# Trunk and mixture of experts joined in one program block with one PSUM tensor, and the expert weight ring entered one piece earlier

**Profiler page.** How to read it: one execution, slowest core, us unless ns; L and a number is a source line. 1 busy time by engine, 2 the same in 40 slices (tenths; PEclk the granted TensorE clock), 3 DMA queues, 4 the chain that set the end, 5 groups by cost and what they waited for, 6 DMA issues and landing times.

```text
span 443.4 us, 7662 instructions; the slowest of 8 cores (436.4 to 443.4 us)
## 1 busy us (share of the span) xinstructions
PE 336.9 (76%) x3254; PEld 183.1 (41%) x3254; DVE 179.5 (40%) x325; ACT 135.3 (31%) x219; POOL 7.8 (2%) x30
## 2 busy tenths in 40 slices
PE   3999989989987988969999658466456666547563
PEld 3996668866655566636433112111012111111121
DVE  2627898577849941233645211121112211121221
ACT  3565656795747843342111000000000000000000
POOL 2000000010010000010000000000000000000000
PEclk9989999999997588886999965856766865885689
DMA  7997553666999269489599999999999999999992
GB/s 187 342 340 252 172 187 123 205 211 239 322 327 346 96 200 309 163 250 319 170 302 336 340 347 344 345 333 356 316 333 348 341 344 336 341 343 334 340 343 67
DMA packets 20475, 124.69 MB, mean 281 GB/s; under 512 B 3110, under 2 KB 4470, under 8 KB 5850
## 3 DMA queue, kind: packets, MB, share of 16 engines
q1 hardware_dynamic: 20442, 124.20, 83.4%
HBM read 123.99 MB, written 0.20 MB: 280 GB/s over the span
## 4 chain that ended last, share of the span: by engine, by line
DMA 45%; PE 9%; DVE 0%; issue 0%; SPq 0%; ACT 0%
DMA ring<-in_moe_gate 23%; DMA ring<-in_moe_down 15%; DMA ring<-in_moe_up 7%; PE moe_gu L1203 4%; PE moe_ob L135 2%; PE moe_yb L1203 1%; PE moe_fb L1226 1%; SPq L1133 0%; PE moe_gu L1187 0%; PE moe_yb L1172 0%; PE moe_fb L1289 0%; PE moe_rb L1166 0%; DVE once L1380 0%; PE moe_gu L1257 0%; ACT scatter L1301 0%
## 5 line engine op out<-in xcount | busy, mean ns | idle before, releaser
L1203 PE MATMUL moe_gu<-ring,xe 128*32 128x512 f32 x496 | 87.0, 781 | 44.7 <-DMA ring<-in_moe_gate 33.7
L1380 DVE STREAM_TRANSPOSE once<-moe_gu 128x512 f32<-128x512 f32 x32 | 22.9, 716 | 121.6 <-PE moe_gu L1203 121.4
L1317 ACT ACTIVATE sg<-moe_fb 128x96 f32<-128x96 f32 x32 | 8.0, 250 | 180.4 <-PE moe_fb L1226 180.4
L1203 PEld LDWEIGHTS moe_gu<-ring,xe 128*32 128x32 f32 x496 | 13.8, 123 | 81.5 <-issue 67.5
L1386 DVE STREAM_TRANSPOSE once<-moe_gu 128x512 f32<-128x512 f32 x32 | 22.9, 717 | 44.8 <-PE moe_gu L1203 44.7
L516 PE MATMUL trunk_big<-w,ctxT 128*128 128x512 f32 (+1 forms) x144 | 39.7, 424 | 0.1
L1203 PE MATMUL moe_yb<-ring,xs 128*32 128x512 f32 x128 | 19.5, 684 | 15.5 <-DMA ring<-in_moe_down 14.5
L516 PEld LDWEIGHTS trunk_big<-w,ctxT 128*128 128x128 f32 (+1 forms) x144 | 26.5, 191 | 11.1 <-issue 4.5
L1226 PEld LDWEIGHTS moe_fb<-once,both 128*32 128x32 f32 x512 | 18.5, 138 | 27.7 <-issue 26.3
L260 ACT ACTIVATE work<-trunk_big 128x1200 f32<-128x1200 f32 x16 | 18.7, 1171 | 26.2 <-PE trunk_big L252 26.2
L1203 PE MATMUL moe_rb<-ring,xs 128*32 128x512 f32 x96 | 17.5, 808 | 11.2 <-DMA ring<-in_moe_down 9.2
(11 more groups left out here) (212 smaller groups left out, 431.7 us busy)
## 6 DMA issues: line engine op xcount, KB each, us to landing
ring<-in_moe_gate SPq DMA_DIRECT2D x31, 1024.0 KB, 32.6
ring<-in_moe_up SPq DMA_DIRECT2D x31, 1024.0 KB, 32.8
ring<-in_moe_down SPq DMA_DIRECT2D x31, 1024.0 KB, 32.6
ring<-in_ffn SPq DMA_DIRECT2D x12, 1024.0 KB, 7.7
ring<-in_kv SPq DMA_DIRECT2D x3, 1024.0 KB, 11.0
ring<-in_wq SPq DMA_DIRECT2D x2, 1024.0 KB, 9.3
ring<-in_wo SPq DMA_DIRECT2D x2, 1024.0 KB, 12.4
ring<-in_ctx SPq DMA_DIRECT2D x4, 361.0 KB, 8.5
```

What stands on the lines that cost most here:

```text
L1203: last = nc.tensor.matmul(bank[t * ST:(t + 1) * ST, :], operand(t), w[:, t * BANK:(t + 1) * BANK], start=start, stop=stop)
L1380: nc.vector.transpose(parts[:, 2 * (p % 2), :], gu[:, 2 * p % 3, :]).then_inc(gate_out, 1)
```

**Timings so far.**

- time, median of 3 runs: 446.04 us (445.32 to 447.42)
- time of the profiled execution: 445.38 us
- its span on the slowest core: 443.4 us (cores: 436.4 to 443.4)
- PE busy: 336.9 us (76%)
- DVE busy: 179.5 us (40%)
- ACT busy: 135.3 us (31%)
- DMA: 124.69 MB, mean 281 GB/s
- mean granted TensorE clock: 0.823

**Task.**

```python
x = x + tanh(g_xattn[0]) * attention0(layernorm(x), ctx)      # 16 heads of 32
x = x + tanh(g_ffn[0])   * ternary_ffn(layernorm(x))          # 512 -> 2048 -> 512, quantised
x = x + tanh(g_xattn[1]) * attention1(layernorm(x), ctx, ctx) # temperature of each head from a small MLP
x = x + tanh(g_ffn[1])   * mixture(layernorm(x))

def mixture(x):                       # 8 experts, each takes its k = 100 // 8 * 2 = 24 best rows
    logits = einsum('bsd,ed->bse', x, gate_w)
    affinity = transpose(softmax(logits), (0, 2, 1))
    gating, idx = top_k(affinity, k)
    x_in = x[bidx, idx]
    h = silu(einsum('bekd,eid->beki', x_in, w_gate)) * einsum('bekd,eid->beki', x_in, w_up)   # i = 2048
    x_e = einsum('beki,edi->bekd', h, w_down)
    return zeros_like(x).at[bidx, idx].add(gating[..., None] * x_e)
```

**Patch.** Both stages now return five functions, one per engine, and one block runs on each engine the trunk's function and then the mixture's. Nothing lies between them but semaphores: no barrier, no clearing; all semaphores belong to one owner and are cleared once, at the end. The 8 PSUM banks are one tensor for both stages. GpSimd gets two new waits on the trunk's semaphores, since it writes where the trunk's data lies.

The pieces that go to the two places used once are 1 and 2 instead of 0 and 1. Piece 0 takes the first ring slot, so the first load of the mixture's loop (piece 26) waits for one product instead of three. Piece 1 now lies where `parts` is written, so the transposes of the first product wait for two products instead of one, and `gated` is cleared after three products instead of two. In front of the routing TensorE runs 10 idle matmuls instead of 6, in another bank.

The diff without its changes of indentation:

```diff
-NSLOT, TRUNK_SLOTS, ONCE = len(MOE_SLOTS), 19, 2
+NSLOT, TRUNK_SLOTS, ONCE = len(MOE_SLOTS), 19, (1, 2)
...
 def trunk_stage(nc, S, A):
-    with ExitStack() as ctx:
-        m = Mem(nc, ctx, "trunk")
+    m = S.m.part("trunk")
...
-        big = m.ps("big", [P, 8, BANK])
+    big = S.big
...
-                        S.load_expert_piece(sp, k + ONCE)
+                S.load_expert_piece(sp, k if k < ONCE[0] else k + len(ONCE))
...
                 sp.wait_ge(T1.turned_mm, DC * ROUNDS)
-                S.load_expert_piece(sp, 0)
+        S.load_expert_piece(sp, ONCE[0])
                 expert_pieces(20, 21, own_slots=False)
                 sp.wait_ge(T1.pv_mm, DC * ROUNDS)
-                S.load_expert_piece(sp, 1)
+        S.load_expert_piece(sp, ONCE[1])
...
 def mixture_stage(nc, S, A, out):
-    with ExitStack() as ctx:
-        m = Mem(nc, ctx, "moe")
-        sb, ps, sem = S.late, m.ps, m.sem
+    sb, sem = S.late, S.m.part("moe").sem
...
-        gu = ps("gu", [P, 3, BANK])
-        fb = ps("fb", [P, 2, BANK])
-        yb, ob, rb = (ps(n, [P, BANK]) for n in ("yb", "ob", "rb"))
+    gu, fb = S.big[:, 0:3, :], S.big[:, 3:5, :]
+    yb, ob, rb = (S.big[:, k, :] for k in (5, 6, 7))
...
-                for n in range(NSLOT + ONCE, NPIECES - 1):
-                    sp.wait_ge(w_used, n - NSLOT + 1)
+        for n in range(NSLOT + len(ONCE), NPIECES - 1):
+            sp.wait_ge(w_used, 1 if n == NSLOT + len(ONCE) else n - NSLOT + 1)
                     S.load_expert_piece(sp, n)
...
+    def gpsimd(pool):
+        pool.wait_ge(S.second.parts_ready, 2)
                 nc.gpsimd.memset(upto, 1.0).then_inc(pool_own, 1)
...
+        pool.wait_ge(S.second.pv_mm, DC * ROUNDS)
                 nc.gpsimd.iota(slot[:], [[1, CAP]], base=1, channel_multiplier=0,
...
-                pool.wait_ge(w_used, 2)
+        pool.wait_ge(w_used, ONCE[1] + 1)
                 nc.gpsimd.memset(gated, 0.0).then_inc(zeros_done, 1)
...
-                keep_busy(nc, S, ob, 6)
+        keep_busy(nc, S, rb, 10)
                 pe.wait_ge(xs_ready, 1)
...
                 def gate_leaves(n, p):
-                    dve.wait_ge(w_used, n + 1)
+            dve.wait_ge(w_used, max(n, ONCE[0]) + 1)
...
+        def ring_turn(n):
+            turn, at = divmod(n - len(ONCE) if n > ONCE[-1] else n, NSLOT)
+            return turn, MOE_SLOTS[at]
...
+        S.m, S.big = m, m.ps("big", [P, 8, BANK])
+        trunk, mixture = trunk_stage(nc, S, A), mixture_stage(nc, S, A, out)
+
+        with nc.Block() as block:
+
+            @block.sync
+            def _(sp):
+                trunk.sync(sp)
+                mixture.sync(sp)
...
+            @block.vector
+            def _(dve):
+                trunk.vector(dve)
+                mixture.vector(dve)
```

More of the change, by code:

```diff
@@ L1 @@
+from collections import namedtuple
 from contextlib import ExitStack
@@ L129 @@
     pass
+Programs = namedtuple("Programs", "sync gpsimd tensor scalar vector")
 def keep_busy(nc, S, bank, count):
@@ new lines, in trunk_stage @@
+    w_high, w_rest, ctx_high, ctx_rest, kv_mm, k_act, k_dve, v_act = (
+        sem(n) for n in ("w_high", "w_rest", "ctx_high", "ctx_rest", "kv_mm", "k_act", "k_dve", "v_act"))
+    abs_act, abs_dve, part_sum, sum_out, rounded, tern_ready = (sem(n) for n in ("abs_act", "abs_dve", "part_sum", "sum_out", "rounded", "tern_ready"))
+    var_ready, std_ready = sem("var_ready"), sem("std_ready")
+    norms = [Norm(nc, S, turn, var_ready, std_ready) for turn in range(3)]
+    Q = Queries(nc, S, m)
+    score0_mm, max0_ready, first_sum_mm = sem("score0_mm"), sem("max0_ready"), sem("first_sum_mm")
@@ new lines, in trunk_stage, with piece, arrived @@
+    first_set, first_sum_bank = big[:, 0:HPC, :], big[:, 4, :]
+    tops0, y0 = big[:, 5, :], big[:, 5, :]
+    def piece(kind, n):
+        return S.ring[TURN[kind, n][0]]
+    def arrived(kind, n):
+        slot, turn = TURN[kind, n]
+        return S.ring_in[slot], 16 * (turn + 1)
+    T0 = Turned(nc, S, m, "at0", 0, KT0, VT0, S.QM, big[:, 0:4, :], [big[:, 4, :]], y0, piece("wo", 0), arrived("wo", 0))
+    T1 = Turned(nc, S, m, "at1", 1, KT1, VT1, S.QMs, big[:, 0:4, :], [big[:, 4, :], big[:, 5, :]], big[:, 6, :], piece("wo", 1), arrived("wo", 1))
@@ new lines, in trunk_stage, with squared, head_banks @@
+    SETS = NE_BUF = 4
+    mb, tops1 = big[:, 5, :], big[:, 6, :]
+    SQUARES_ACT = [h for h in range(NH) if h % 3 == 2]
+    def squared(n):
+        on_act = sum(h <= n for h in SQUARES_ACT)
+        return (square_act, on_act) if n in SQUARES_ACT else (square_dve, n + 1 - on_act)
+    def head_banks(h):
+        return big[:, 2 * (h % SETS):2 * (h % SETS) + 2, :]
+    W_BEFORE = [0, DC, DC + 2, DC + 4]
+    halves = slice(0, PIECE // 2), slice(PIECE // 2, PIECE)
+    quarters = [slice(i * D, (i + 1) * D) for i in range(DC)]
@@ new lines, in tensor, with unit, sum_partitions, first_scores @@
+    def tensor(pe):
+        def unit(u, first=0, end=UNIT_MM):
+            kind, layer, g = UNITS[u]
+            if first == 0:
+                if u == LAST_VALUES:
+                    pe.wait_ge(first_exp, NH - SETS + 1)
+                else:
+                    pe.wait_ge(*unit_left(u - 2))
+            bank = unit_bank(u)
+            w = W[0 if kind == "K" else 1]
+            before = W_BEFORE[2 * layer + (kind == "V")]
+            for k in range(first, end):
+                if g == 0 and k in (0, UNIT_MM // 2):
+                    pe.wait_ge(w_rest, before + (2 if k else 1))
+                i, (sw, sc) = k // len(SPLIT), SPLIT[k % len(SPLIT)]
+                start, stop = k == 0, k == UNIT_MM - 1
+                if kind == "K":
+                    o, cols = g // 2, UNIT_COLS[g % 2]
+                    last = nc.tensor.matmul(bank[:, 0:cols.stop - cols.start], w[:, sw, i * D + o * P:i * D + (o + 1) * P], ctxT[:, sc, i, cols],
+                                            start=start, stop=stop)
+                else:
+                    last = nc.tensor.matmul(bank[0:SIZES[g], :], ctxT[:, sc, i, g * P:g * P + SIZES[g]], w[:, sw, i * D:(i + 1) * D],
+                                            start=start, stop=stop)
+            if end == UNIT_MM:
+                if u in SUM_UNITS:
+                    last = sum_partitions(SUM_UNITS[u], bank)
+                last.then_inc(kv_mm, 1)
+        def sum_partitions(n, bank):
+            pe.wait_ge(part_sum, n + 1)
+            return nc.tensor.matmul(bank[:, SUM_AT:SUM_AT + 1], S.ones[:], S.abs_sum[:, n:n + 1], start=True, stop=True, skip_group_check=True)
+        for i in range(DC):
+            for n, (sw, sc) in enumerate(((0, 0), (1, 0), (0, 1))):
+                if n == 0:
+                    pe.wait_ge(w_high, i + 1)
+                    pe.wait_ge(ctx_high, i + 1)
+                elif n == 1:
+                    pe.wait_ge(w_rest, i + 1)
+                else:
+                    pe.wait_ge(ctx_rest, i + 1)
+                for u in range(V0):
+                    o, cols = u // 2, UNIT_COLS[u % 2]
+                    last = nc.tensor.matmul(unit_bank(u)[:, 0:cols.stop - cols.start], W[0][:, sw, i * D + o * P:i * D + (o + 1) * P], ctxT[:, sc, i, cols],
+                                            start=(i == 0 and n == 0), stop=(i == DC - 1 and n == 2))
+                    if i == DC - 1 and n == 2:
+                        last.then_inc(kv_mm, 1)
+        pe.wait_ge(ident_done, 2)
+        pe.wait_ge(*unit_left(0))
+        Q.transpose(pe, 0, big[:, 0, :])
+        unit(V0)
+        pe.wait_ge(*unit_left(1))
+        pe.wait_ge(*arrived("wq", 0))
+        Q.project(pe, 0, 0, big[:, 1, :], piece("wq", 0))
+        pe.wait_ge(*unit_left(5))
+        Q.project(pe, 0, 1, big[:, 5, :], piece("wq", 0))
+        def first_scores(step):
+            c, half = divmod(step, 2)
+            if step == 0:
+                pe.wait_ge(k_act, len(FIRST_KEYS_ACT))
+                pe.wait_ge(k_dve, len(FIRST_KEYS_DVE))
+                pe.wait_ge(Q.q_out, 1)
+            else:
+                pe.wait_ge(max0_ready, step)
+            if step == 2:
+                pe.wait_ge(Q.q_out, 2)
+            for g in range(HPC):
+                rows = slice(g * DH, (g + 1) * DH)
+                last = nc.tensor.matmul(first_set[0:NQ, g, 0:KHALF], S.QM[rows, c, 0, :], KT0[rows, c, half * KHALF:(half + 1) * KHALF], start=True, stop=True)
+            last.then_inc(score0_mm, 1)
+        def fill(first, end):
+            k = first
+            while k < end:
+                u, at = divmod(k, UNIT_MM)
+                stop = min(end - u * UNIT_MM, UNIT_MM)
+                unit(u, at, stop)
+                k = u * UNIT_MM + stop
+        at, end = FILL_FROM * UNIT_MM, FILL_TO * UNIT_MM
+        for step in range(2 * DC):
+            first_scores(step)
+            if step == SUM_STEP:
+                sum_partitions(0, first_sum_bank).then_inc(first_sum_mm, 1)
+            fill(at, min(end, at + FILL))
+            at = min(end, at + FILL)
```

(240 more changed lines are left out.)

1601 lines of the change are left out of this document (629 added, 972 removed).

**Predicted.** The prediction took loads to bound the kernel from the first expert product on. Barrier 1.4 us plus release 1.7 less 0.4 gave 2.7; with clearing 0.8, 3.5 us: 446.0 - 3.5 = 442.5 us, between 440.6 and 444.8.

**Effect.** Run time went down by 1.1%.

| | before | after |
|---|---|---|
| time, median (each of 4 runs) | 445.68 us (444.94 to 447.42) | 440.74 us (440.31 to 441.42) |
| ratio to before | | 0.9885, 95% interval 0.9852 to 0.9918 |
| span of the profiled execution, slowest core | 443.4 us (core 0) | 439.3 us (core 7) |
| mean span of its eight cores | 439.8 us | 436.7 us |
| DVE, ACT busy | 179.5, 135.3 us | 179.4, 135.3 us |

A second measurement of the changed kernel, beside three variants and with 19 runs of the kernel before, gave 441.33 us against 445.29 us, a ratio of 0.9909 (0.9881 to 0.9937). The change makes the kernel faster by 4.0 to 4.9 us. The forecast was 3.5 us. In a few runs some cores show a lower granted clock and the run takes 13 to 21 us longer; the ratios, and the means over all runs, leave these out.

What follows compares the result with a forecast made beforehand.

Steps and rivals of the forecast that it cites:

- the queue of weight loads: At the stage change: the loads' idle stretch, about 5 us, exceeds the gain, so all 2.7 us reach the end.
- the ten idle matmuls: Ahead of the routing: they last 3.6 us and may take some tenths back, leaving 1.4 of the barrier's 1.7 us.
- strongest rival: In the routing: longer unbroken TensorE work brings the half clock, giving back 2.5 us, for 445 us; no separate chance given.
- The barrier: Between the trunk's last sum and the mixture's first work: removing it saves 1.7 us, counted as 1.4 us.
- The release by the first product: First load of the mixture's loop: issued 1.7 us earlier, less 0.4 us because product 0's transposes wait for product 1.
- The clearing behind the output: At the kernel's end: one clearing of semaphores with its barrier falls away, estimated at 0.8 us.

**Why the prediction fell short: the right path, the wrong sign for the idle matmuls.**

**The main cause, forecast and met: the queue of weight loads stood idle for less time.** The prediction said that from the first expert product on the loads set the end, that the queue stands idle at the stage change because all slots are full, and that each microsecond of it is a microsecond of the end. The idle stretch, counted on the mean of the cores from the trunk's last sum on, went from 5.5 us to 2.5 and 1.9 us in the two profiled executions of the changed kernel, and the mean span of the eight cores over all runs went from 439.9 to 436.5 us. Five other variants fall in line: with 6.0, 4.1, 3.5, about 2.9 and 3.1 us of idle stretch the mean span was 440.2, 438.6, 438.1, 437.9 and 437.4 us, the last two out of order by 0.5 us. From 226 to 425 us, when the stream runs again, the queue moved 339 GB/s before and 337 after on the mean of the cores. By the Trainium skill, page "DMA: Bandwidth & Descriptors", section "Specifications", the limit of HBM is about 358 GB/s per core. By that figure the stream itself has, as an estimate, 5 to 6% left. The trace agrees with it as a bound of the long stretch only, since in single windows of 2 us a core moved 422 GB/s before and 438 after.

**The failed step: the ten idle matmuls, wrong in sign.** The prediction let the longer row of idle matmuls in front of the routing take back 0.3 us and named as its strongest rival that longer unbroken work of TensorE brings the half clock into the routing. It is the other way round. The joined kernel with the new order took 443.53 us with six of them and 441.33 us with ten, 2.2 us less; with the old order 442.99 and 441.85 us, 1.1 us less, which its intervals do not tell from nothing. They cost nothing, because without the barrier they begin as soon as TensorE's last trunk matmul is out, last 2.9 us and not the 3.6 us forecast, and end 0.7 us before the normed rows are ready. And they help: behind them no core fell to 1.2 GHz for more than 3.4 us in the routing. This is the kernel before, where core 0 falls to 1.2 GHz in the routing and core 3 does not (windows of 10 us: us, busy of PE, PEld, DVE, ACT, POOL, PEclk, DMA share, GB/s):

```profile
196.00:206.00 10.00, 9.88 (x32) 7.15 (x32) 4.26 (x19) 4.02 (x8) 1.36 (x6) 0.54 1.01 295
```

```profile
195.00:205.00 10.00, 8.32 (x42) 5.63 (x42) 4.96 (x22) 3.95 (x8) 1.35 (x6) 1.00 0.98 301
```

Core 0 had stood idle for 2.54 us at the barrier just before. Three of the eight cores of that execution held the half clock for 10.2 us, and they needed 19.6 to 20.1 us from the trunk's last sum to the first load of the mixture's loop, piece 26, where the three cores without it needed 16.9 to 17.2. In the joined kernels 8 of 24 profiled cores stood at the half clock for 6.8 us or longer in the routing with six idle matmuls, and 0 of 32 with ten; in the kernels with the barrier it was 7 of 16 with six and 1 of 8 with ten. The Trainium skill says on its page "TensorE: Matmul & The Clock Gate", section "What's actually happening", that "the default state is throttled, and activity releases the throttle". By that rule more idle matmuls help, and the traces of the joined kernels agree. Core 0 of the kernel before does not: it stayed at 1.2 GHz for 10.2 us, with TensorE busy for 9.88 of 10 us. Behind a barrier ten idle matmuls did not shorten the time: the kernel before with ten instead of six took 445.42 us against 444.89, since there they delay the routing themselves.

**The barrier: 1.7 us forecast for it, right for the wait itself.** From the start of the trunk's last sum to the start of the mixture's norm the cores needed 2.50 us on the mean, and 0.79 us after. The joining alone, with the six idle matmuls of before and the pieces in the old order, took 442.99 us against 445.29, 2.3 us less (1.3 to 3.1 by its interval). With the pieces in the old order it is the largest part of the change. Joining and new order together, with six idle matmuls, took 443.53 us, 1.8 us less than before, so on that way the idle matmuls give more than it.

**The metric is the slowest core, and what the clock did there was left out of the sum.** The prediction read core 0, which was already one of the cores with the long half clock, but priced only the barrier and the release on it. Over all runs the mean of the cores gained 3.4 us and the slowest core 4.0 us. The slowest core lies 3.2 us above the mean in the kernel before, 3.4 us in the changed kernel with only six idle matmuls, and 2.6 us with ten. The long half clock is a likely reason, not a shown one, since the last core is not always one that drew it. In the profiled execution of the changed kernel it was core 7, which kept the full clock and whose trunk had ended last.

**The release by the first product: 1.7 less 0.4 us forecast, a third to two thirds of it measured in time.** The first load is indeed issued 1.7 us earlier. But the pieces that moved put the second piece where the transposes write, so the first transposes wait for the second product, the turn behind them for the transposes, and the second load (piece 27) comes 0.6 us later; the two loads now lie 3.5 us apart instead of 1.2. Between the two the queue is not full: on core 7 of the changed kernel it moved 438 GB/s from 208 to 210 us and 176 from 210 to 212. In the kernel before, this part alone gave 443.51 us against 444.89 (0.9 us by the ratio, an interval that holds zero), in the joined kernel 441.33 against 441.85 (0.5 us, which is not told from nothing either). The idle stretch shrank by 1.5 us in the kernel before and by 1.1 us in the joined one, and the mean span of the cores by 1.3 and 0.8 us.

**The clearing behind the output: 0.8 us forecast, none measured.** From the issue of the output to the end of the span the cores take 4.39 us before and 4.37 us after, and the time lies 2.0 and 2.1 us above the span. The price of a barrier between two busy stages was carried over to the end of the kernel, where neither the span nor the time shows it.

So the sum was 3.5 us with two terms too high (the release by 0.4 to 0.8 us, the clearing by 0.8 us), one too low (the joining, 2.3 us measured for the 1.7 of the barrier, a difference within its interval) and one of the wrong sign (the idle matmuls, 1.1 to 2.2 us given instead of 0.3 taken). This last one is the step that failed most. That the forecast came as near as it did is luck in part, since these errors cancel. Why TensorE's clock falls on some cores of an execution and not on others with the same program is not settled by these runs. Nor is it shown whether the four more idle matmuls help by the work that they add or by the wait that they shorten from 1.7 to 0.7 us, since both change together.

**What to carry to other kernels.**

Where a full ring of loads sets the end, look at the one place where the queue runs dry and count back from there: a barrier of 1.7 us in front of a serial chain was worth all of itself here. Idle matmuls belong where the engine would wait anyway, and a thing to look at is the wait that is left behind them: with none left they sat on the path (ten behind the barrier), with 0.73 us no core of these kernels held the half clock for more than 3.4 us, with 1.65 us a third of the cores held it for 6.8 us. When a load is released earlier, look at the next one as well, since the memory that was given up for it may hold that one back.

**What the runs showed of the hardware.**

- A stretch at the half clock can last while TensorE is busy all the time: 10.2 us on three cores of the kernel before, with PE busy for 9.88 of 10 us on core 0.
- A wait of 2.54 us of TensorE stood ahead of such stretches, and after the same kind of wait (2.70 us) core 3 of the same execution kept the full clock. Which cores fall differs from execution to execution of one program: cores 3, 4 and 5 in one execution of the changed kernel with six idle matmuls, cores 1, 3 and 6 in another (6.8 us each).
- A half clock of 6.8 us in this routing costs 2.4 us (16.15 against 13.74 us from the last sum to the issue of piece 26 in the changed kernel with six idle matmuls), one of 3.4 us costs 0.9 us (14.63).
